# A four-layer graph network on one core: the dense stage moved into the ranking's program, the residual rows into the first pass, and the gathers written out

## The edit

- `dense_in` is gone. A class `Dense` does its work inside the program of `place_edges`: VectorE, TensorE, ScalarE and SyncE go on to it when their part of the ranking is done, while GpSimd still scatters. It takes four input buffers (the ranking's scratch memory) and PSUM tiles of the ranking, relu is done in place, ScalarE copies only the products, VectorE copies the transposed tile, and only `table_a` is stored.
- `gcn_first` loads `x` and the group's own rows of `table_a` and adds bias and own rows itself (two more VectorE operations for a group). One PSUM tile instead of two holds the sums, four instead of two banks hold the typed products, and ScalarE makes all eight copies of them, in turn with the relu.
- The gathers of all eight passes are written out for the case of one round: no loop, the index read straight from the slots in SBUF, no copy of it by VectorE, one wait for each gather instead of two for nine, and no bounds check. Unused slots now hold valid row numbers (the partition's number, times four for the typed table), so their rows are fetched too; they meet a zero column in the one-hot matrix.

```diff
 
-def place_edges(nc, m, w, src, dst, etype, w_in, w_out):
+def place_edges(nc, m, w, gates, x, src, dst, etype, w_in, w_out):
...
-        ends = {"fwd": sb("dst_sb", [EP, ET], I32), "rev": sb("src_sb", [EP, ET], I32)}
-        et = sb("type_sb", [EP, ET], I32)
-        ws = {"fwd": sb("w_in_sb", [EP, ET], F32), "rev": sb("w_out_sb", [EP, ET], F32)}
-        ew = sb("ew_sb", [EP, ET], F32)
-        ti, tj, tk = (sb(f"tmp_{n}", [EP, ET], I32) for n in "ijk")
-        tf, tb = sb("tmp_f", [EP, ET], F32), sb("tmp_b", [EP, ET], BF16)
+        scratch = sb("scratch", [P, 4 * GN], F32)
+        ws_in, ws_out, ew, tf, *whole_ones = (scratch[0:EP, i * ET:(i + 1) * ET] for i in range(10))
+        dst_sb, src_sb, et, ti, tj, tk = (t.bitcast(I32) for t in whole_ones)
+        ends, ws = {"fwd": dst_sb, "rev": src_sb}, {"fwd": ws_in, "rev": ws_out}
...
+        d = Dense(nc, m, w, gates, x, [scratch[:, q * GN:(q + 1) * GN] for q in range(4)], pr[:, :, :].rearrange("p n w -> p (n w)"),
+                  [t[:, :, :].rearrange("p n (j d) -> p (n j) d", d=D) for t in (po, pw)], {"in": ph, "out": pt})
 
...
                 for s in names:
                     sp.dma_start(m.meta[s][0:R_EXTRA, :].rearrange("(p a) w -> p (a w)", p=P),
                                  empty[:, :, :].rearrange("p a w -> p (a w)")).then_inc(s_filled, 16)
                 sp.wait_ge(s_load, 16 * 5)
                 sp.wait_ge(s_weights, 16 * len(w.loads))
+                sp.wait_ge(s_ready, 1)
+                d.sync(sp)
+                sp.wait_ge(s_slots, 32)
 
...
-                pool.memset(empty[:, :, 0:2], BIG).then_inc(s_empty, 1)
+                pool.iota(empty[:, :, 0], [[0, R_EXTRA // P]], base=0, channel_multiplier=1).then_inc(s_empty, 1)
+                pool.iota(empty[:, :, 1], [[0, R_EXTRA // P]], base=0,
+                          channel_multiplier=TYPES).then_inc(s_empty, 1)
...
+                for s in names:
+                    pool.dma_start(m.slots[s][:, 0:NG, :, :].rearrange("p g k w -> p (g k w)"),
+                                   m.meta[s][0:R_EXTRA, :].rearrange("(p a) w -> p (a w)", p=P)).then_inc(s_slots, 16)
+                for s in names:
+                    pool.memset(m.slots[s][:, NG:NG + 2, :, 0:2], 0)
+                    pool.memset(m.slots[s][:, NG:NG + 2, :, 2:3].bitcast(F32), -1.0)
+                    pool.memset(m.slots[s][:, NG:NG + 2, :, 3:MW], 0).then_inc(s_clear, 1)
+                pool.wait_ge(s_clear, 2)
 
...
+                dve.wait_ge(s_weights, 16 * len(w.loads))
                 dve.wait_ge(s_root, 2)
+                dve.sem_inc(s_done, 1)
+                d.vector(dve)
 
...
+                d.scalar(act)
...
+                pe.wait_ge(s_weights, 16 * len(w.loads))
+                pe.wait_ge(s_done, 1)
+                d.tensor(pe)
+
+        place_late(nc, m, grp, late, pay, empty, scratch, d.hT[0])
...
-    def gather(self, pool, rc, g, par, gi):
-        base = pool.snap(rc * gi)
-        with pool.Fori(base, base + rc) as n:
-            pool.wait_ge(self.s_slots[par], (n + 1) * 2)
-            pool.wait_ge(self.s_summed[par], n * TILES + 1)
-            pool.sem_inc(self.s_order[0], 1)
-            for k in range(TILES):
-                pool.indirect_dma_start(self.m.gath[par][k][:, :], None, self.table,
-                                        bass.IndirectOffsetOnAxis(ap=self.idx[par][:, 0, k:k + 1], axis=0),
-                                        bounds_check=self.table.shape[0] - 1,
-                                        oob_is_err=False).then_inc(self.s_gath[par][k], 16)
+    def gathers(self, pool):
+
+        rc = self.count(pool)
+
+        def row(par, k, at):
+            pool.indirect_dma_start(self.m.gath[par][k][:, :], None, self.table,
+                                    bass.IndirectOffsetOnAxis(ap=at, axis=0)).then_inc(self.s_gath[par][k], 16)
+
+        def several(g, par, gi):
+            base = pool.snap(rc * gi)
+            with pool.Fori(base, base + rc) as n:
+                pool.wait_ge(self.s_idx[par], n + 1)
+                pool.wait_ge(self.s_summed[par], (n + 1) * TILES)
+                pool.sem_inc(self.s_order[0], 1)
+                for k in range(TILES):
+                    row(par, k, self.idx[par][:, 0, k:k + 1])
+
+        with pool.If(rc < 2):
+            for g in range(NG):
+                par, gi = g % 2, g // 2
+                for k in range(TILES):
+                    pool.wait_ge(self.s_summed[par], gi * TILES + k + 1)
+                    row(par, k, self.all[:, g, k, self.word:self.word + 1])
+        with pool.If(rc > 1):
+            pairs(pool, several)
+
+    def at(self, g):
+        return slice(g, g + 1) if isinstance(g, int) else bass.ds(g, 1)
+
+    def fill_idx(self, dve, par, g):
+
+        dve.tensor_copy(self.idx[par][:, :, :], self.all[:, self.at(g), :, self.word]).then_inc(self.s_idx[par], 1)
 
     def fill(self, dve, par, n, g):
 
-        dve.wait_ge(self.s_summed[par], n * TILES + 1)
+        dve.wait_ge(self.s_summed[par], (n + 1) * TILES)
         dve.sem_inc(self.s_order[1], 1)
-        at = slice(g, g + 1) if isinstance(g, int) else bass.ds(g, 1)
-        dve.tensor_copy(self.idx[par][:, :, :], self.all[:, at, :, self.word]).then_inc(self.s_slots[par], 1)
         dve.tensor_copy(self.val[par][:, :, :, :],
-                        self.all[:, at, :, W_COL:W_COL + self.words].bitcast(F32)).then_inc(self.s_slots[par], 1)
...
+def at4(gp, n):
+
+    return gp * 4 + n, n % 2, gp * 2 + n // 2, n % 4
+
+
+def slots4(eng, ahead, slot):
+
+    ahead(*at4(0, 0))
+    ahead(*at4(0, 1))
+    slot(at4(0, 0), None)
+    ahead(*at4(0, 2))
+    slot(at4(0, 1), at4(0, 0))
+    with eng.Fori(0, (NG - 5) // 4) as gp:
+        for n in range(2, 6):
+            ahead(*at4(gp, n + 1))
+            slot(at4(gp, n), at4(gp, n - 1))
+    for g in range(NG - 3, NG):
+        if g + 1 < NG:
+            ahead(*at4(0, g + 1))
+        slot(at4(0, g), at4(0, g - 1))
+    slot(None, at4(0, NG - 1))
+
+
+class Dense:
...
+    def sync(self, sp):
+        x, A = node_rows(self.x, pad=False), node_rows(self.m.A)
+
+        def load(g, par, gi, q):
+            frm = x(g)
+            if not (isinstance(g, int) and g < 4):
+                sp.wait_ge(self.s_pT, g - 3)
+                sp.sem_inc(self.s_order, 1)
+            sp.dma_start(self.xt[q][0:frm.shape[0], :], frm).then_inc(self.s_in[q], 16)
+
+        def store(g, par, gi, q):
+            sp.wait_ge(self.s_a, g + 3)
+            sp.sem_inc(self.s_order, 1)
+            sp.dma_start(A(g), self.a[par][:, :]).then_inc(self.s_out[par], 16)
+        for g in range(4):
+            load(*at4(0, g))
...
+    def tensor(self, pe):
+        self.gates.early_pe(pe, self.pc)
+        pe.sem_inc(self.s_a, 2)
+
+        def slot(a, b):
+            if a:
+                g, par, gi, q = a
+                pe.wait_ge(self.norm.s_h, g + 1)
+                if not (isinstance(g, int) and g == 0):
+                    pe.wait_ge(self.s_hT, g)
+                transposes(pe, self.pT, self.xt[q], self.m.ident, range(J)).then_inc(self.s_pT, 1)
+            if b:
+                g, par, gi, q = b
+                pe.wait_ge(self.s_hT, g + 1)
+                pe.wait_ge(self.s_a, g + 1)
+                weights(pe, self.pn[par], self.hT[par], self.w.W0).then_inc(self.s_pn, 1)
+
+        def nothing(g, par, gi, q):
+            pass
+        slots4(pe, nothing, slot)
+
+    def vector(self, dve):
+        self.gates.early_dve(dve, self.pc)
+
+        def ahead(g, par, gi, q):
+            dve.wait_ge(self.s_in[q], (gi // 2 + 1) * 16 if isinstance(g, int) else (g - q) * 4 + 16)
+            self.norm.stats(dve, v3(self.xt[q]), g, par, gi)
+            self.norm.affine(dve, g, par, gi)
+
+        def slot(a, b):
+            if a:
+                g, par, gi, q = a
+                dve.wait_ge(self.s_pT, g + 1)
+                if not (isinstance(g, int) and g < 2):
+                    dve.wait_ge(self.s_pn, g - 1)
+                dve.tensor_copy(self.hT[par][:, :], self.pT[:, :]).then_inc(self.s_hT, 1)
+        slots4(dve, ahead, slot)
+
+    def scalar(self, act):
+        def relu(g, par, gi, q):
+            self.norm.relu(act, v3(self.xt[q]), v3(self.xt[q]), g, par, gi)
+
+        def product(g, par, gi, q):
+            act.wait_ge(self.s_pn, g + 1)
+            if not (isinstance(g, int) and g < 2):
+                act.wait_ge(self.s_out[par], gi * 16)
+            act.copy(v3(self.a[par]), self.pn[par]).then_inc(self.s_a, 1)
+
+        def ahead(g, par, gi, q):
+            self.norm.roots(act, g, par, gi)
+            if not (isinstance(g, int) and g < 3):
+                product(g - 3, 1 - par, gi - 2 + par, (q + 1) % 4)
+            relu(g, par, gi, q)
+
+        def slot(a, b):
+            pass
+        slots4(act, ahead, slot)
+        for g in range(NG - 3, NG):
+            product(*at4(0, g))
...
         pT = [ps(f"pT{k}", [P, GH], F32) for k in range(H)]
```

(116 more changed lines are left out.)

139 lines of the change are left out of this document (26 added, 113 removed).

## The program it belongs to

```python
h = jnp.maximum(_layernorm(x, axis=-1), 0.0)
x = x + _L0_gnn_ref(h, edge_index, batch0, L0_gnn_W, L0_gnn_b)
...
# _L0_gnn_ref: row/col are the edges' ends, with one self loop for each node
xw = x @ W
deg = jax.ops.segment_sum(jnp.ones_like(col, dtype=xw.dtype), col, num_segments=N)
dinv = jnp.where(deg > 0, jax.lax.rsqrt(deg), 0.0)
norm = dinv[row] * dinv[col]
msg = xw[row] * norm[:, None]
out = jax.ops.segment_sum(msg, col, num_segments=N) + b
...
# L1: two typed convolutions, four weight matrices chosen by edge_type_4
# L2: gated sums along both directions of the edges; L3: three more convolutions like L0
```

## Where the time went without the edit

| | us |
|---|---|
| median of three runs | 7163.95 |
| lowest, highest | 7144.74, 7165.37 |
| the profiled execution's own time | 7151.95 |
| its span in the trace | 7150.3 |

### Profiler output for the unedited kernel

One profiled execution on the slowest core, in us unless ns is written; L12 is line 12 of the kernel. 1 busy time (PEld: TensorE's weight loads), 2 busy tenths in 40 slices (PEclk: granted clock), 3 DMA queues, 4 the chain that ended last, 5 costly groups with the idle time before them and its releaser, 6 DMA issues. The chain is left out here.

```text
span 7150.3 us, 115976 instructions
## 1 busy us (share of the span) xinstructions
PE 5577.0 (78%) x25341; PEld 3674.6 (51%) x25341; DVE 4548.4 (64%) x15720; ACT 2746.7 (38%) x6225; POOL 4869.1 (68%) x4400
## 2 busy tenths in 40 slices
PE   7888888565777779996776888788867777776776
PEld 4555555354444445554444766555545555554554
DVE  8989888675555544445666999699864333433444
ACT  5666666584444432223443000266642232221000
POOL 5777777534445447776776777677757777776776
PEclk9999999787888889998888999899977777777777
DMA  1000000365666668886775444477754434444554
GB/s 38 3 3 3 3 3 3 104 247 180 232 227 229 229 220 303 306 301 226 257 267 187 161 161 157 172 251 256 254 175 131 129 122 125 131 131 133 165 173 151
DMA packets 348545, 1170.73 MB, mean 164 GB/s; under 512 B 105765, under 2 KB 113489, under 8 KB 322852
## 3 DMA queue, kind: packets, MB, share of 16 engines
q1 hardware_dynamic: 209668, 956.77, 36.6%
q0 software_dynamic: 138784, 212.98, 13.0%
HBM read 597.10 MB, written 597.60 MB: 167 GB/s over the span
## 5 line engine op out<-in xcount | busy, mean ns | idle before, releaser
L703 POOL DMA_INDIRECT gath<-table_a,gcn_first_idx x441 | 439.8, 997 | 435.8 <-DVE gcn_first_val L714 298.5
L274 POOL DMA_INDIRECT meta_fwd<-pay_fwd,idx x400 | 500.8, 1252 | 231.1 <-issue 171.6
L703 POOL DMA_INDIRECT gath<-table_b,gated_idx x441 | 510.0, 1156 | 216.2 <-issue 121.7
L703 POOL DMA_INDIRECT gath<-table_b,gate_out_idx x441 | 511.0, 1159 | 168.7 <-issue 163.5
L1139 PE MATMUL gcn_first_pt<-w_typed,gcn_first_hT 128*128 128x512 f32 x784 | 454.8, 717 | 186.2 <-DVE gcn_first_tab L1148 186.2
L703 POOL DMA_INDIRECT gath<-typed,rgcn_first_idx x441 | 458.1, 1039 | 195.3 <-issue 120.3
L703 POOL DMA_INDIRECT gath<-table_a,gcn_idx x441 | 456.3, 1035 | 190.3 <-issue 127.3
L703 POOL DMA_INDIRECT gath<-table_a,gcn_last_idx x441 | 471.9, 1070 | 159.0 <-issue 128.2
L274 POOL DMA_INDIRECT meta_rev<-pay_rev,idx x400 | 487.7, 1219 | 121.8 <-issue 121.8
L703 POOL DMA_INDIRECT gath<-typed,rgcn_second_idx x441 | 454.5, 1031 | 165.6 <-issue 126.8
L430 ACT ACTIVATE hotw<-hotc,part_fwd 125x128 bf16<-125x128 bf16 x1200 | 394.2, 391 | 448.7 <-DVE hotc L343 448.1
(11 more groups left out here) (336 smaller groups left out, 14296.3 us busy)
## 6 DMA issues: line engine op xcount, KB each, us to landing
typed<-gcn_first_tab SPq DMA_DIRECT2D x49, 2048.0 KB, 7.3
typed<-rgcn_first_tab SPq DMA_DIRECT2D x49, 2048.0 KB
gate_sums<-gate_out_u SPq DMA_DIRECT2D x49, 1024.0 KB
gated_u<-gate_sums SPq DMA_DIRECT2D x49, 1024.0 KB
table_a<-dense_a SPq DMA_DIRECT2D x49, 512.0 KB, 2.6
x_state<-dense_x SPq DMA_DIRECT2D x49, 512.0 KB, 3.6
gcn_first_xt<-x_state SPq DMA_DIRECT2D x49, 512.0 KB
x_state<-gcn_first_xo SPq DMA_DIRECT2D x49, 512.0 KB
```

The costliest lines, as they stand in the source:

```text
L274: pool.indirect_dma_start(m.meta[s][:, :], bass.IndirectOffsetOnAxis(ap=idx[:, at:at + 1], axis=0), pay[s][:, c * UN + u, :], None, bounds ...
L703: pool.indirect_dma_start(self.m.gath[par][k][:, :], None, self.table, bass.IndirectOffsetOnAxis(ap=self.idx[par][:, 0, k:k + 1], axis=0), ...
```

## Forecast, written ahead of the run

ScalarE was taken to bound the dense stage, transfers the first pass, GpSimd's gathers five passes. The sum 105 + 150 + 150 = 405 us took 7164 to about 6760 us; no range was given, but a slower end near 7610 us.

## Measured

Faster: a run takes 4.3% less time than it did.

The kernel after takes 6845.78 us (median of 8 runs, 6844.13 to 6854.95) beside 7160.01 us before (8 runs, 7142.0 to 7174.98). The ratio is 0.9565, with a 95% interval of 0.9551 to 0.9578, so it is 314 us faster. The prediction gave about 6760 us, a gain of 405 us.

What follows compares the result with a forecast made beforehand.

Steps and rivals of the forecast that it cites:

- the dense stage: Stretch from about 1355 to 1699 us, bounded by ScalarE: 4.8 us for a group, about 105 us gained with overlap and boundary.
- the first pass: Four banks copied by ScalarE end TensorE's 186 us wait; transfers then bound at 15.3 us for a group, about 150 us less.
- the gathers of the others: GpSimd's gathers without bounds check and loop: 1.23 us instead of 1.30, about 30 us in each of five passes, 150 in all.
- 100 us in the stage: Dense stage at 4.8 us for a group: 235 us where 335 were taken.
- 15 lost at the start: Ahead of the first pass: a start of some 15 us, taken off the dense stretch's gain.
- something for the boundary: Ahead of the first pass: the boundary between programs is saved; no size of its own was given.
- The overlap with the scatters: Last scatter index at 1318.6 us, last scatter at 1350.0, so only some 30 us of the dense stage can lie under scatters.
- The fear that fetching the unused slots' rows would lengthen each indirect DMA: Strongest way to end slower: indirect DMA from 1.00 to 1.20 us, 700 us over 3,528 gathers, ending near 7610 us.

## Afterwards

### Why the prediction was right in sum, and where its steps failed

The prediction said 6760 us, as a gain of 405 us: 105 in the dense stage, 150 in the first pass and 150 in the gathers of the others. The median fell by 314 us to 6846. The traces, whose spans differ by 299 us, give a loss of 64 us, a gain of 261 and a gain of 103. Against the forecast the dense stage is 169 us short, the first pass 111 us over and the gathers 47 us short. That the sum came within 86 us of the measured time is in part luck, since the miss of the first pass covered about half of the other two.

The main cause of the gain is the first pass: TensorE's typed products no longer wait for VectorE. With their copies put back as they were (two PSUM banks, VectorE making three of eight), and all else as in the new kernel, the pass went from 660 to 998 us and the whole kernel to 7172.6 us, 1.0034 of before. Both halves of the change to the copies count: with four banks and VectorE sharing the pass took 833 us, with two banks and ScalarE alone 768.

- **The dense stage was forecast at 4.8 us for a group and a gain of 105 us; it took 8.4 us for a group and lost 64.** This step failed. It took ScalarE's work as the limit and did not follow the order of SyncE's queue. There the load of group n+1 stands behind the store of group n-3, and this store waits for a copy that ScalarE makes only after the statistics of group n. So one load was in flight whatever the four buffers, and VectorE idled 3.5 to 3.9 us for each. With each store put behind the load of one group more, and nothing else changed, a group took 4.7 us and the kernel 6671.8 us. All of the 174 us lie ahead of the first pass, which then began 110 us earlier than in the kernel before. The estimate of ScalarE's cycle was right; the queue decided. The forecast's own terms (100 us in the stage, 30 under the scatters, 15 lost at the start, something for the boundary) come to 115 us or more, not to the 105 that it gives.
- **The overlap with the scatters was forecast at 30 us.** The order of sizes holds: VectorE's first statistics of the dense stage start at 1330.5 us instead of 1362.3, while the last scatter ends at 1350.3. What moving the stage under the scatters is worth by itself was not measured.
- **The first pass was forecast to lose TensorE's wait for VectorE's copies and to go from 18 to near 15.3 us for a group, held by transfers.** The mechanism is right: the wait went from 186 us to nothing, and DMA is full in the middle of the pass (a share of 1.01 from 1884 to 2227 us). TensorE is busy 96% of the same window, and which of the two holds the pass was not tried. The height of the new bound was taken wrongly. The 298 GB/s of the second pass was read as the ceiling for DMA, but that pass was held by TensorE, at a DMA share of 0.86. Dividing by the share, 298/0.86 and the first pass's own 222/0.63, would have given an estimate of about 350 GB/s and 13.4 us for the 4.7 MB of a group. The pass in fact moved 386 GB/s there. From the first to the last start of a group it takes 12.3 us each, where it took 17.7. The forecast also does not follow from its own numbers: 4.7 MB at 298 GB/s take 15.8 us, and 49 times (18 - 15.3) is 132 us, not 150. The step also left out the clock: with the stops gone, the granted clock rose from 0.86 to 0.98 and the mean product fell from 717 to 595 ns, which is 101 us of TensorE's busy time over 784 of them.
- **A rival reading, not in the prediction, was that GpSimd's 298 us of waiting for VectorE held the first pass.** It did not: with the old looped gathers, VectorE's index copy and all, put back into the new kernel the pass took 666 us instead of 660. The wait was a result of the slow cycle.
- **The gathers were forecast at 1.23 us each instead of 1.30, with a gain of 30 us in each of five passes.** The forecast total was 150 us. The pace was 1.245 us and the gain of the seven passes 103 us, about a third less. Where the time would come from was wrong: the 0.30 us of issue between two gathers did not move, and the instruction itself fell from 0.997 to 0.944 us. That is the bounds check: put back alone, it restored 0.997 us and the kernel took 6941 us, 0.9731 of before instead of 0.9565. The last pass gained only 6 us of the 30. In the traces of four more kernels with the same gathers it gained 7 to 17 us, so a part of this is scatter between executions; why it stays below 30 was not tried.
- **The fear that fetching the unused slots' rows would lengthen each indirect DMA was not borne out.** GpSimd's queue moved 239 MB instead of 213. With the bounds check put back, and the added rows still fetched, the median instruction took 0.997 us, as in the kernel before. The prediction had feared 1.20 us and an end near 7610 us. The Trainium skill ("Perfetto Trace Analysis", section "DMA Instruction — SWDGE (GPSIMD)") says that the profiler ends such an instruction when the last descriptor is written, not when the data have moved. That agrees with a length that did not grow with the rows fetched.

### What to carry to other kernels

Several buffers give several loads in flight only if the queue that issues the loads can reach them: for each load, ask what the store ahead of it waits for, and whether that needs the newest load. When two engines drain what TensorE makes, look for the one with a long block of other work ahead of its copies: here it set the pace, and taking it out of the chain and adding banks took the pass from 998 to 660 us. A bandwidth seen in a pass that something else bounds is no ceiling; here the DMA share beside it told more.

### What the runs showed of the hardware

- The bounds check of an indirect DMA of 128 rows costs 53 ns on GpSimd (0.997 beside 0.944 us), even when it drops nothing. Without it the gap of 0.30 us to the next stays, although one register move for each gather is gone.
- DMA moved 386 GB/s over two slices of 171 us in the first pass, by the profile's page of the kernel after:

```profile
DMA  1000000133699978878884545577744444444555
GB/s 51 3 3 3 3 3 3 37 123 124 231 386 386 358 266 311 309 260 272 274 281 157 166 166 171 211 262 262 262 156 145 142 126 134 142 140 149 179 179 152
```

  The Trainium skill ("DMA: Bandwidth & Descriptors", section "Bandwidth") names about 358 GB/s as what one core gets from HBM when both cores of a pair stream, and 435 GB/s as the fabric's ceiling. One core alone went above the first and stayed below the second in these slices.
- After a stop of 3.8 us TensorE's products took 1.04 us each instead of 0.45. The granted clock was 1.00 in the products ahead of the stop (1999.74 to 2002.13 us) and 0.50 in the two behind it (2005.91 to 2007.98 us). So a wait for another engine costs twice in such a pass: the stop, and the matmuls behind it at the lower of the two clock levels (1.2 instead of 2.4 GHz).
